# Half B's events stand one expert later in the last mixture's first half, and that mixture starts nine scan half steps earlier

## The chip, the cores and the metric

One Trainium2 chip, all eight cores. Each core works on one batch row of 512 tokens by 128 features with the same program; the cores exchange nothing. The metric is the device time in microseconds of the slowest core.

## The reference

Four layers, each added to its input after a layer norm: an attention layer, a mixture of eight experts, a spiking layer, and the same mixture again. Cut to the two that the change touches:

```
def lif_step(v, x_t):                     # a spiking neuron, step after step along the tokens
    v = v + (x_t - v) * 0.5
    s = spike(v - 1.0)
    return v * (1.0 - s), s
...
x1 = layernorm(residual + attn_out, ln1_g, ln1_b)
s1 = lif_scan(x1 @ W1.T + b1)             # 512 hidden features, scanned over the tokens
ffn_out = lif_scan(s1 @ W2.T + b2)        # 128 features, scanned over the tokens
x = x + layernorm(x1 + ffn_out, ln2_g, ln2_b)
...
ew, ei = jax.lax.top_k(scores, 2); ew = softmax(ew)
for e in range(8):                        # the mixture: all experts on all tokens
    h = jax.nn.silu(xt @ W1[e]) * (xt @ W3[e])
    out = out + combine[:, e:e + 1] * (h @ W2[e])
```

## The kernel before

Every engine's program is written out by hand in one order; a semaphore stands wherever an engine needs another's result. The 512 tokens are cut into half A (the first 256) and half B. A1, B1, A2 and B2 are the first and second mixture on half A and on half B; A2 needs all of half A's spiking layer, B2 all of half B's.

A mixture works through eight experts `e` with two chunks `c` each. TensorE (PE) does twelve up products for each expert (`up_a` is chunk 0, `up_b` chunk 1; L307 to L309, and L406 to L410 for the first chunk of a half), ScalarE (ACT) a silu for each chunk (L692), VectorE (DVE) the product `hidden` (L1143), PE the down product of the expert before (L428). For A2 the scaling is ACT's (`weighed`, L721) and the adding PE's (L440); for B2 both are DVE's (L1158). Between these, a table on each engine says what else is done at which place: the key `(4, 1)` means behind chunk 1 of expert 4, the key `4` behind everything of expert 4. Half B's spiking layer runs in those places of A2, its "events".

The hidden scan of the spiking layer is cut into 16 segments of 16 tokens on DVE, each with 26 steps of warming up. A step is two instructions, called half steps here: L1202 adds the input, L1212 resets. That makes 83 half steps for half B: those of the warming steps write the small tile `warm_u`, the later ones a strided part of `experts_f`. `meanwhile(n)` and `go_on(chain, n)` issue the next n of them. `ffn_b_end` issues what is left and then L1306, which writes the spikes `f_spike`. From there half B goes: PE's product `ffn_out` (L555), a check by an exact scan on DVE (four L1238, L1321), the output scan `out_check` (L1331, L1232, L1238, L1265, L1269), a count of mismatches on PE (L491, in `count_ffn` and `count_out`), `g_tokens` (L577, L578), the reading of the count (ACT L747), a tiny product (L590, in `g_proved`) that releases `g_stats` on DVE (L1007, L1012, L1344), then `x3_stats` (L1353, L1007, L1012), a reciprocal root on GpSimd (POOL L850, L852), `norm_in(B2)` (L1019), the transposes `features(B2)` on PE (L313) and the split into `x_hi` (ACT L697) and `x_lo` (DVE L1105). Half A has gone through the same chain just before A2, with half B's scan steps strewn into its DVE work, and PE fills its waits there with products on zeros (`keep_warm(n)`, L319, n times).

Of the kernel before, what the change touches and what calls it, by code (L numbers as in the profile page):

```python
# [26 lines left out]
def build_program(nc, dram):  # L27
# [38 lines left out]
    with ctx:  # L66
# [156 lines left out]
        A, B = 0, 1  # L223
        UNITS = [Unit(m * HALVES + h, m, h) for m in range(MOES) for h in range(HALVES)]
        A1, B1, A2, B2 = UNITS
# [76 lines left out]
        def _(pe):  # L302
# [8 lines left out]
            def transposes(bank, src, tiles):  # L311
                for n, j in enumerate(tiles):
                    last = transpose(bank[:, n * P:(n + 1) * P], src[:, j], ident)  # L313
                return last
# [141 lines left out]
            def features(u):  # L456

                h = of_half[u.half]
                pe.wait_ge(h.resn_done, u.moe + 1)
                if u is B1:  # L460
                    pe.wait_ge(of_half[A].lo_done, 1)
                transposes(side0, resn, tiles_of(u.half)).then_inc(h.xT_ps, 1)

            def mixture(u, before, beside):

                for e in range(E):
                    for c in range(CHUNKS):
                        up(u, e, c)
                        if before and (e, c) == (0, 0):
                            down(before, E - 1)  # L470
                        beside.get((e, c), nothing)()
                    if e == 1:
                        router(u)
                        beside.get((e, CHUNKS), nothing)()
                    if e:
                        down(u, e - 1)
                        if e > 1 and u in ASIDE:
                            add(u, e - 2)
                    beside.get(e, nothing)()
# [18 lines left out]
            def count_ffn(h):  # L498
                count_wrong(BEHIND, h, range(FCH), 2, last=False)

            def count_out(h):
                count_wrong(BEHIND, h, (FCH,), 3)
# [56 lines left out]
            def ffn_out(h):  # L559
                to = of_half[h]  # L560
                pe.wait_ge(to.spiked, 1)
                if h == A:
                    pe.wait_ge(s.lif2_split, 1)
                    pe.wait_ge(of_half[B].x1n_done, 1)
                else:
                    pe.wait_ge(of_half[A].lo_done, MOES)
                lif2(h, to.lif2_ps)

            def g_tokens(h):

                pe.wait_ge(s.twice_done, 1)
                pe.wait_ge(of_half[h].wrong_found, 3)
                if h == B:
                    pe.wait_ge(of_half[A].lo_done, MOES)
                for n, j in enumerate(tiles_of(h)):
                    where, t = side0[:, n * P:(n + 1) * P], slice(j * P, (j + 1) * P)
                    mm(where, x1T[:, t], ident, start=True, stop=False)  # L577
                    mm(where, d_spike[:, 0, t], twice[:], start=False, stop=True)  # L578

            def g_proved(h):  # L580

                no, to = check_no(BEHIND, h), of_half[h]
                pe.wait_ge(s.wrong_read, no + 1)
                count = pe.value_load(wrong_count[0:1, no:no + 1].bitcast(i32))
                with pe.If(count > 0):
                    pe.wait_ge(to.redone_f, 1)
                    lif2(h, to.redone_ps)
                    pe.wait_ge(to.proved, BEHIND + 1)
                    g_tokens(h)
                mm(side2[:, 0:1], warmer[:, 0:P], warmer[:, 0:1], start=True, stop=True).then_inc(to.g_ps, 1)  # L590
# [34 lines left out]
            features(A2)  # L625
            keep_warm(3)

            mixture(A2, None, {(4, 1): lambda: ffn_out(B),
                               5: lambda: (count_ffn(B), count_out(B), g_tokens(B)), (6, 0): lambda: g_proved(B),
                               7: lambda: features(B2)})  # L630
            down(A2, E - 1)
            add(A2, E - 2)
            mixture(B2, None, {(0, 0): lambda: add(A2, E - 1)})
# [4 lines left out]
        def _(act):  # L638
# [90 lines left out]
            def mixture(u, beside):  # L729
                for e in range(E):  # L730
                    for c in range(CHUNKS):
                        silu_of(u, e, c)
                        beside.get((e, c), nothing)()
                    if e == 1:
                        top_weights(u, beside.get((e, CHUNKS), nothing))
                        beside.get((e, CHUNKS + 1), nothing)()
                    if u in ASIDE and e:
                        weigh(u, e - 1)
                    beside.get(e, nothing)()
                if weighed_aside(u) == E:  # L740
                    weigh(u, E - 1)
# [7 lines left out]
            def count_behind(h):  # L749
                read_count(BEHIND, h)  # L750
                no, to = check_no(BEHIND, h), of_half[h]
                act.wait_ge(s.wrong_read, no + 1)
                count = act.value_load(wrong_count[0:1, no:no + 1].bitcast(i32))
                with act.If(count > 0):

                    act.wait_ge(to.redone_ps, 1)
                    fill_out(h, to.redone_d)
# [34 lines left out]
            def ffn_keep(h):  # L792

                act.wait_ge(of_half[h].spiked, 1)
                activation(f_keep[:, :, h * HN + 1:(h + 1) * HN + 1], f_spike[:, :, span(h)], ACT.Copy,
                           scale=-HALF, bias=HALF).then_inc(of_half[h].kept, 1)
# [4 lines left out]
            def out_fill(h):  # L801
                to = of_half[h]
                act.wait_ge(to.lif2_ps, 1)
                fill_out(h, to.d_filled)
# [13 lines left out]
            out_fill(A)  # L818
            count_behind(A)
            features(A2)  # L820
            mixture(A2, {(4, 1): lambda: ffn_keep(B), 4: lambda: out_fill(B), 5: lambda: count_behind(B),
                               7: lambda: features(B2)})
            mixture(B2, {(0, 0): lambda: copy_sum(A2, moe_out[1])})

# [161 lines left out]
        def _(dve):  # L986
# [13 lines left out]
            def meanwhile(steps=1):  # L1000

                for chain in running:
                    go_on(chain, steps)
# [158 lines left out]
            def mixture(u, before, beside):  # L1162

                for e in range(E):
                    for c in range(CHUNKS):
                        gate_product(u, e, c)
                        if (e, c) != (1, CHUNKS - 1):
                            meanwhile(3)
                        if before and (e, c) == (0, 0):
                            weigh(before, E - 1)  # L1170
                        beside.get((e, c), nothing)()
                    if e == 1:
                        route(u)
                        meanwhile(3)
                    if e and u not in ASIDE:
                        weigh(u, e - 1)
                    beside.get(e, nothing)()
# [130 lines left out]
            def ffn_check(h, between=nothing):  # L1308
                between()
                if h == B:  # L1310

                    dve.wait_ge(of_half[A].proved, ffn.check + 1)
                meanwhile(2)
                dve.wait_ge(of_half[h].kept, 1)
                dve.wait_ge(of_half[h].f_filled, 2 * FCH)
                for c in range(FCH):
                    ins = st.did(scan(ffn, h, c))
                    meanwhile()
                st.settle(ins)
                count_room(ffn, h)  # L1320
                v.scalar_tensor_tensor(mismatch[:, 0:FCH], f_u[:, :, span(h)], V_TH, f_spike[:, :, span(h)],  # L1321
                                       ALU.is_ge, ALU.not_equal).then_inc(of_half[h].wrong_found, 1)
                meanwhile()

            def out_check(h):

                dve.wait_ge(of_half[h].d_filled, 1)
                if h == B:

                    dve.wait_ge(of_half[A].proved, BEHIND + 1)  # L1330
                ins = st.did(v.tensor_tensor_scan(d_u[:, 0, span(h)], all_half[:], d_in[:, 0, span(h)],  # L1331
                                                  d_u[:, 0, HN - 1:HN] if h else 0.0, ALU.mult, ALU.add))
                meanwhile()
                st.settle(ins)
                rescan(out, h)
                check(out, h, mismatch[:, FCH:FCH + 1])
# [58 lines left out]
            go_on(ffn_a)  # L1395
            ffn_spikes(A)
            ffn_check(A, lambda: running.append(ffn_b))
            meanwhile(8)
            out_check(A)
            meanwhile(11)  # L1400
            g_stats(A)
            meanwhile(2)
            x3_stats(A)
# [6 lines left out]
            def ffn_b_end():  # L1410
# [1 line left out]
                running.clear()  # L1412
                ffn_spikes(B)

            mixture(A2, None, {(3, 1): ffn_b_end, 4: lambda: (ffn_check(B), out_check(B)), 5: lambda: g_stats(B),
                               6: lambda: x3_stats(B)})
            norm_in(B2)
            split_in(B2)
            mixture(B2, None, {})
# [52 lines left out]
```

## Time and profile before

| | before |
|---|---|
| three runs, us | 194.71, 195.20, 195.68 (median 195.2) |
| the profiled execution, us | 194.87 |
| its slowest core's span, us | 193.1 (core 5; the others 191.7 to 192.5) |
| around the span, us | 1.77 |
| PE, DVE, ACT, POOL busy, of the span | 81%, 78%, 34%, 14% |
| chain that ended last, by engine | DVE 44%, PE 43%, issue 6%, ACT 4%, POOL 2% |

The span is from the first to the last instruction of a core, and the device time is 1.77 us more than the longest of them. The trace has every core's instructions, with times from that core's own start. A2 takes core 5's time from 136.3 us to 168.5 us, B2 from there to the end. Busy shares are means over stages: what counts here is which wait ends last at the start of A2 and at the start of B2.

### The profile page before, as it was taken

The page shows a single profiled execution, that of the slowest core. Times are in us where ns is not written, and L with a number is a line of the kernel's source. Part 1 is how long each engine was busy: PE and PEld are TensorE (multiplying, and loading weights), DVE is VectorE, ACT ScalarE, POOL GpSimd, SP SyncE. Part 2 cuts the span into 40 slices and gives each one's busy share as a digit, 9 for nine tenths or more (in the row PEclk, how much of TensorE's full clock was granted, in tenths as well). Part 3 has the DMA queues.
Part 4 walks back from the last instruction along what each step waited for, and adds up shares of the span by engine and source line. Part 5 has one row for each costly group of instructions (what it writes and reads, how often), then busy time and mean ns, then how long its engine had stood idle before and what let it go on. Part 6 is the DMA issues. An engine that isn't in the chain of part 4 may idle for free.

```text
span 193.1 us, 3231 instructions; the slowest of 8 cores (191.7 to 193.1 us)
## 1 busy us (share of the span) xinstructions
PE 156.3 (81%) x1027; PEld 122.7 (64%) x1027; DVE 151.6 (78%) x632; ACT 65.6 (34%) x180; POOL 27.2 (14%) x58
## 2 busy tenths in 40 slices
PE   7799999999899998681029963586889869999992
PEld 2557779998899974440003542242689759899992
DVE  0796588666689999898999998999988896447662
ACT  3269233333364431226000055000344532553330
POOL 4605840800300002110000100003000001100000
PEclk9999999999999999999556998599999996999999
DMA  4996000000000000000000000000000000000000
GB/s 95 306 354 239 3 2 0 3 2 0 0 3 2 0 3 0 3 0 0 0 0 2 0 3 0 0 0 0 0 5 2 0 0 5 0 27 3 2 0 27
DMA packets 2818, 5.27 MB, mean 27 GB/s; under 512 B 368, under 2 KB 1648, under 8 KB 2672
## 3 DMA queue, kind: packets, MB, share of 16 engines
q1 hardware_dynamic: 2800, 5.06, 8.5%
q8 instruction: 8, 0.13, 0.3%
q14 instruction: 10, 0.08, 0.1%
HBM read 4.80 MB, written 0.26 MB: 26 GB/s over the span
## 4 chain that ended last, share of the span: by engine, by line
DVE 44%; PE 43%; issue 6%; ACT 4%; POOL 2%; POOLq 0%; DVEq 0%; ACTq 0%
DVE seg_v L1212 11%; PE down_bank L428 10%; DVE warm_u L1202 7%; PE down_bank L319 6%; DVE hidden L1143 4%; DVE experts_f L1202 3%; PE up_b L307 3%; DVE rkv_u L1202 2%; PE up_a L307 2%; PE up_b L309 2%; PE up_b L308 2%; DVE experts_f L1238 2%; PE up_a L308 2%; PE up_a L309 2%; PE side L313 2%
## 5 line engine op out<-in xcount | busy, mean ns | idle before, releaser
L319 PE MATMUL down_bank<-warmer 128*128 128x512 bf16 x124 | 35.2, 430 | 13.9 <-DVE rkv_u L1202 12.6
L428 PE MATMUL down_bank<-down_w,hidden 128*128 128x128 f32 x256 | 34.9, 280 | 1.9 <-DVE acc L1158 1.1
L428 PEld LDWEIGHTS down_bank<-down_w,hidden 128*128 128x128 f32 x256 | 31.8, 194 | 3.2 <-issue 3.0
L319 PEld LDWEIGHTS down_bank<-warmer 128*128 128x128 bf16 x124 | 12.8, 108 | 29.7 <-DVE rkv_u L1202 13.0
L1212 DVE SCALAR_TENSOR_TENSOR seg_v<-warm_u 128x64 f32<-128x64 f32 (+2 forms) x106 | 20.9, 213 | 1.0
L692 ACT ACTIVATE silu<-up_a 128x256 f32<-128x256 f32 x32 | 12.3, 385 | 22.8 <-PE up_a L309 18.8
L307 PE MATMUL up_a<-x_hi,experts_lo 128*128 128x256 f32 x56 | 19.0, 340 | 0.8 <-DVE hidden L1143 0.8
L307 PE MATMUL up_b<-x_hi,experts_lo 128*128 128x256 f32 x64 | 19.0, 296 | 0.5 <-DVE hidden L1143 0.4
L309 PE MATMUL up_b<-x_lo,experts_hi 128*128 128x256 f32 x64 | 18.2, 285 | 0.0
L308 PE MATMUL up_b<-x_hi,experts_hi 128*128 128x256 f32 x64 | 18.2, 285 | 0.0
L1143 DVE TENSOR_TENSOR hidden<-silu,up_a 128x256 f32<-128x256 f32 x32 | 13.4, 418 | 5.6 <-ACT silu L692 5.5
L1143 DVE TENSOR_TENSOR hidden<-silu,up_b 128x256 f32<-128x256 f32 x32 | 13.3, 417 | 4.4 <-ACT silu L692 4.4
L692 ACT ACTIVATE silu<-up_b 128x256 f32<-128x256 f32 x32 | 12.3, 386 | 11.8 <-PE up_b L309 11.1
L308 PE MATMUL up_a<-x_hi,experts_hi 128*128 128x256 f32 x56 | 16.0, 286 | 0.0
L309 PE MATMUL up_a<-x_lo,experts_hi 128*128 128x256 f32 x56 | 16.0, 285 | 0.0
L721 ACT ACTIVATE weighted<-down_bank,comb 128x128 f32<-128x128 f32 x30 | 9.4, 365 | 13.0 <-PE down_bank L428 13.0
L307 PEld LDWEIGHTS up_b<-x_hi,experts_lo 128*128 128x128 f32 x64 | 12.3, 193 | 1.0 <-DVE hidden L1143 0.9
L308 PEld LDWEIGHTS up_b<-x_hi,experts_hi 128*128 128x128 f32 x64 | 12.4, 193 | 0.0
L309 PEld LDWEIGHTS up_b<-x_lo,experts_hi 128*128 128x128 f32 x64 | 12.3, 193 | 0.0
L307 PEld LDWEIGHTS up_a<-x_hi,experts_lo 128*128 128x128 f32 x56 | 10.7, 192 | 1.6 <-DVE hidden L1143 0.8
L1202 DVE SCALAR_TENSOR_TENSOR warm_u<-seg_v,f_steps 128x64 f32<-128x64 f32 x50 | 10.9, 219 | 0.5
L1158 DVE SCALAR_TENSOR_TENSOR acc<-down_bank,comb,acc 128x128 f32<-128x128 f32 x24 | 7.3, 347 | 5.0 <-PE down_bank L428 5.0
(232 smaller groups left out, 295.9 us busy)
## 6 DMA issues: line engine op xcount, KB each, us to landing
experts_f<-in_experts SPq DMA_DIRECT2D x4, 512.0 KB, 8.3
down_w<-in_down SPq DMA_DIRECT2D x1, 1024.0 KB, 10.5
x_tok<-in_x SPq DMA_DIRECT2D x1, 256.0 KB, 3.8
attn_w<-in_attn_w SPq DMA_DIRECT2D x1, 256.0 KB, 5.2
rkvo_w<-in_rkvo SPq DMA_DIRECT2D x1, 256.0 KB, 10.2
lif_w<-in_lif_w SPq DMA_DIRECT2D x1, 256.0 KB, 10.6
lif_f<-in_lif_w SPq DMA_DIRECT2D x1, 256.0 KB, 11.3
out_x<-moe_out SPq DMA_DIRECT2D x2, 128.0 KB, 1.9
```

The lines of the kernel that those rows point to most:

```text
L307: mm(out, w_lo, m_hi, start=True, stop=False)
L308: mm(out, w_hi, m_hi, start=False, stop=False)
L309: return mm(out, w_hi, m_lo, start=False, stop=True)
L313: last = transpose(bank[:, n * P:(n + 1) * P], src[:, j], ident)
L319: mm(bank[:], warmer[:, 0:P], warmer[:], start=True, stop=True)
L428: last = mm(down_bank[:, at * C:(at + 1) * C], hidden[:, e % 2, c, j * P:(j + 1) * P], down_w[:, e, c], start=(c == 0), stop=(c == CHUNKS ...
L692: activation(silu[:, c, span(u.half)], up_banks[c][0][:, 0:HN], ACT.Silu).then_inc(s.silu_done, 1)
L721: last = activation(weighted[:, e % 2, at], down_bank[:, at * C:(at + 1) * C], ACT.Copy, scale=comb[:, j, e:e + 1])
L1143: v.tensor_tensor(hidden[:, e % 2, c, span(u.half)], silu[:, c, span(u.half)], up_banks[c][1][:, 0:HN], ALU.mult).then_inc(s.gated, 1)
L1158: ins = v.scalar_tensor_tensor(target[:, j], down_bank[:, at * C:(at + 1) * C], comb[:, j, e:e + 1], source[:, j], ALU.mult, ALU.add)
L1202: done[n] = chain.did(v.scalar_tensor_tensor(u_i, seg_v[h][:, c:d, 0:count], HALF, x_i, ALU.mult, ALU.add))
L1212: done[n] = chain.did(v.scalar_tensor_tensor(seg_v[h][:, c:d, 0:count], u_i, V_TH, u_i, ALU.is_lt, ALU.mult))
```

## The change

No instruction is added or removed on any engine. Ahead of A2, `out_check(A)` stands six half steps of half B's scan earlier on DVE, and `g_stats(A)` three more; the nine half steps are issued inside A2. On PE, ACT and DVE every event of half B stands one expert later in A2 (`x3_stats(B)` behind expert 7 now). `features(B2)` on PE is written behind the mixture and no longer as the event `7` of it.

```
@@ tensor engine
-            mixture(A2, None, {(4, 1): lambda: ffn_out(B),
-                               5: lambda: (count_ffn(B), count_out(B), g_tokens(B)), (6, 0): lambda: g_proved(B),
-                               7: lambda: features(B2)})
+            mixture(A2, None, {(5, 1): lambda: ffn_out(B),
+                               6: lambda: (count_ffn(B), count_out(B), g_tokens(B)), (7, 0): lambda: g_proved(B)})
+            features(B2)
             down(A2, E - 1)
             add(A2, E - 2)
@@ scalar engine
-            mixture(A2, {(4, 1): lambda: ffn_keep(B), 4: lambda: out_fill(B), 5: lambda: count_behind(B),
+            mixture(A2, {(5, 1): lambda: ffn_keep(B), 5: lambda: out_fill(B), 6: lambda: count_behind(B),
                                7: lambda: features(B2)})
@@ vector engine
             ffn_check(A, lambda: running.append(ffn_b))
+            meanwhile(2)
+            out_check(A)
             meanwhile(8)
-            out_check(A)
-            meanwhile(11)
             g_stats(A)
...
-            mixture(A2, None, {(3, 1): ffn_b_end, 4: lambda: (ffn_check(B), out_check(B)), 5: lambda: g_stats(B),
-                               6: lambda: x3_stats(B)})
+            mixture(A2, None, {(4, 1): ffn_b_end, 5: lambda: (ffn_check(B), out_check(B)), 6: lambda: g_stats(B),
+                               7: lambda: x3_stats(B)})
```

On PE before the change, from half B's small product L590 in A2 on (`side2<-warmer`): the rest of expert 6, and behind it expert 7.

```order
L590 MATMUL side2<-warmer 128x1
L307 MATMUL up_b1<-x_hi,experts_lo 128x256
L308 MATMUL up_b1<-x_hi,experts_hi 128x256
L309 MATMUL up_b1<-x_lo,experts_hi 128x256
L307 MATMUL up_b3<-x_hi,experts_lo 128x256
L308 MATMUL up_b3<-x_hi,experts_hi 128x256
L309 MATMUL up_b3<-x_lo,experts_hi 128x256
L428 MATMUL down_bank<-down_w,hidden 128x128 x4
L440 MATMUL side1<-weighted,consts 128x256
L307 MATMUL up_a1<-x_hi,experts_lo 128x256
L308 MATMUL up_a1<-x_hi,experts_hi 128x256
L309 MATMUL up_a1<-x_lo,experts_hi 128x256
```

On PE with the change, from the same product on: the rest of expert 7, and behind it half B's transposes L313.

```order
L590 MATMUL side2<-warmer 128x1
L307 MATMUL up_b1<-x_hi,experts_lo 128x256
L308 MATMUL up_b1<-x_hi,experts_hi 128x256
L309 MATMUL up_b1<-x_lo,experts_hi 128x256
L307 MATMUL up_b3<-x_hi,experts_lo 128x256
L308 MATMUL up_b3<-x_hi,experts_hi 128x256
L309 MATMUL up_b3<-x_lo,experts_hi 128x256
L428 MATMUL down_bank<-down_w,hidden 128x128 x4
L440 MATMUL side1<-weighted,consts 128x256
L313 MATMUL side0<-consts,resn 128x128 x2
```

Between L590 and L313 one expert's twelve up products, down product (L428) and addition (L440) are gone; they stand ahead of `ffn_out(B)` (L555) now. The neighbours of L313 itself are the same.

On DVE, the end of half B's chain as a difference: its last statistics, its norm (`resn`) and its split (`x_lo`).

```order
 L1007 BN_STATS ln_res_stats<-res 128x6 x2
 L1012 BN_AGGR ln_res_mv<-ln_res_stats 128x2 x2
-L1143 TENSOR_TENSOR hidden<-silu,up_a 128x256
-L1143 TENSOR_TENSOR hidden<-silu,up_b 128x256
 L1019 TENSOR_SCALAR resn<-res,ln_res_mv,ln_res_rstd 128x128 x2
 L1105 TENSOR_TENSOR x_lo<-side,x_hi 128x256
```

The two products of expert 7 no longer stand between the statistics and the norm; they stand ahead of `x3_stats(B)`, where those of expert 6 stood.

## Rows read from the trace of the kernel before

**Rows 1.** All cores: span and mean granted TensorE clock.

```profile
core 5: 193.1 us, clock 0.938
core 6: 192.5 us, clock 0.933
```

**Rows 2.** PE's timeline, core 5, ahead of A2: start, us, line, idle before.

```profile
127.34 0.27 PE L491 MATMUL side<-mismatch,ones_b 128*1 128x256 bf16 x1 [0.57 <-DVE mismatch L1269]
128.99 0.18 PE L590 MATMUL side<-warmer 128*128 128x1 bf16 x1
135.32 0.44 PE L313 MATMUL side<-consts,resn 128*128 128x128 f32 x2 [1.82 <-DVE resn L1019]
```

**Rows 3.** DVE's timeline, core 5, the same stretch.

```profile
127.72 0.22 DVE L1202 SCALAR_TENSOR_TENSOR warm_u<-seg_v,f_steps 128x64 f32<-128x64 f32 x1
127.98 0.23 DVE L1212 SCALAR_TENSOR_TENSOR seg_v<-warm_u 128x64 f32<-128x64 f32 x1
...
130.19 0.49 DVE L1007 BATCH_NORM_STATS2 ln_g_stats<-side 128x6 f32<-128x128 f32 x2
```

**Rows 4.** Timeline of core 6, the same stretch.

```profile
128.32 0.37 PE L491 MATMUL side<-mismatch,ones_b 128*1 128x256 bf16 x1
130.24 0.17 PE L590 MATMUL side<-warmer 128*128 128x1 bf16 x1
130.82 0.29 DVE L1007 BATCH_NORM_STATS2 ln_g_stats<-side 128x6 f32<-128x128 f32 x1
```

**Rows 5.** PE's timeline, core 5: first products of experts 3 and 4 of A2.

```profile
145.89 0.47 PE L307 MATMUL up_a<-x_hi,experts_lo 128*128 128x256 f32 x1
...
148.63 0.47 PE L307 MATMUL up_a<-x_hi,experts_lo 128*128 128x256 f32 x1
```

**Rows 6.** DVE's timeline, core 5, early in A2.

```profile
139.79 0.27 DVE L1202 SCALAR_TENSOR_TENSOR experts_f<-seg_v,f_steps 128x64 f32<-128x64 f32 x1
140.09 0.27 DVE L1212 SCALAR_TENSOR_TENSOR seg_v<-experts_f 128x64 f32<-128x64 f32 x1
...
144.40 0.42 DVE L1143 TENSOR_TENSOR hidden<-silu,up_a 128x256 f32<-128x256 f32 x1 [0.22 <-ACT silu L692]
```

**Rows 7.** Timelines of PE and DVE, core 0: A2's first product, and its end.

```profile
136.18 0.36 PE L406 MATMUL up_a<-x_hi,experts_lo 128*128 128x256 f32 x1
...
160.20 0.18 PE L590 MATMUL side<-warmer 128*128 128x1 bf16 x1
...
160.43 0.50 DVE L1007 BATCH_NORM_STATS2 ln_g_stats<-side 128x6 f32<-128x128 f32 x2 [1.31 <-PE side L590]
...
161.92 0.60 PE L440 MATMUL side<-weighted,consts 128*128 128x256 f32 x2
...
165.11 0.60 DVE L1019 TENSOR_SCALAR resn<-res,ln_res_mv,ln_res_rstd 128x128 f32<-128x128 f32 x2 [0.51 <-POOL ln_res_rstd L852]
...
165.77 0.44 PE L313 MATMUL side<-consts,resn 128*128 128x128 f32 x2 [0.40 <-DVE resn L1019]
...
167.18 0.47 PE L406 MATMUL up_a<-x_hi,experts_lo 128*128 128x256 f32 x1
```

**Rows 8.** PE's timeline, core 5: A2's first product, a wait inside, B2's first product.

```profile
136.32 0.36 PE L406 MATMUL up_a<-x_hi,experts_lo 128*128 128x256 f32 x1
...
158.67 0.27 PE L491 MATMUL side<-mismatch,ones_b 128*1 128x256 bf16 x1 [1.54 <-DVE mismatch L1269]
...
168.55 0.47 PE L406 MATMUL up_a<-x_hi,experts_lo 128*128 128x256 f32 x1
```

**Rows 9.** Windows, core 5: stretch, its length, busy time of PE, PEld, DVE, ACT, POOL, then PE's clock.

```profile
159.80:163.10 3.30, 3.30 (x17) 3.21 (x17) 1.92 (x8) 0.77 (x2) 0.93 (x2) 0.50 0.03 7
```

**Rows 10.** PE's timeline, core 0: the longest wait ahead of A2.

```profile
122.66 0.60 PE L491 MATMUL side<-mismatch,ones_b 128*1 128x256 bf16 x4 [3.74 <-DVE mismatch L1321]
```

**Rows 11.** Windows, core 0, around it.

```profile
119.00:122.60 3.60, 0.00 (x0) 0.00 (x0) 3.60 (x10) 0.43 (x1) 0.00 (x0) 1.00 0.00 0
123.40:126.60 3.20, 3.20 (x9) 1.03 (x7) 3.03 (x13) 0.00 (x0) 0.00 (x0) 0.50 0.00 0
```

## The prediction, made before the changed kernel was run

> **What bounds the kernel now.** I looked at the cores first. Core 5 is the slowest at 193.1 us, core 6 has 192.5 [rows 1]; the device time of this execution is 194.87 us, 1.77 more than core 5's span, and the median of the three runs shown, 195.2, is 0.33 above it. I make the sum against 194.87 and add 0.33 at the end.
>
> Then I read the timelines at two places. The first is the way into A2: half A's tail on DVE, which feeds `features(A2)`. On core 5 DVE starts `g_stats(A)` at 130.19 [rows 3], though PE's releasing product L590 had started at 128.99 [rows 2]; DVE is late because it issues half steps. A2's transposes on PE then wait 1.82 us for DVE [rows 2]. So DVE bounds this stretch, by about a microsecond only.
>
> The second is the way into B2, read on core 0, where nothing disturbs it. L590 starts at 160.20, DVE's `g_stats(B)` follows 0.23 later, DVE's norm L1019 at 165.11 after waiting 0.51 for POOL's root, PE's transposes L313 at 165.77 after waiting 0.40 for that norm, and B2's first product at 167.18 [rows 7]. Half B's chain therefore sets the start of B2, not A2's arithmetic: PE has finished expert 7 and stands still for it. From L590 to B2's first product it is 167.18 - 160.20 = 6.98 us. The reader should see that this chain has no slack, and that expert 7 is the cover PE has while it runs.
>
> **The change part by part.** *A2 starts sooner.* Nine half steps go from ahead of `g_stats(A)`; one is 0.26 us (127.72 to 127.98 [rows 3]), so DVE alone would be 9 x 0.26 = 2.34 us sooner. But then it waits for L590, which stands behind PE's fillers (`keep_warm(9)`, `keep_warm(3)`) and the two counts. On core 5 PE waited 0.57 us for the output check [rows 2], which is now there in time (it is six half steps, 1.56 us, sooner), so L590 moves by 0.57. DVE needs 0.23 behind it [rows 7], so it had 130.19 - 128.99 - 0.23 = 0.97 to spare: core 5 gains 0.57 + 0.97 = 1.54. On core 6 PE goes from the fillers into the count L491 without any wait, and the spare is 130.82 - 130.24 - 0.23 = 0.35 [rows 4]: it gains 0.35. The bounds are 0.35 and 2.34; I use each core's own value. The 20 fillers behind L590 start with it and, as A2's transposes waited 1.82 us [rows 2] before, still end before these are due: no cost; uncovered they would give back whatever of the gain is over 1.82.
>
> *Cheaper half steps early in A2.* The chain is nine steps behind, so nine half steps on `warm_u` at 0.26 stand there in place of nine on `experts_f` at 0.30 (139.79 to 140.09). DVE has its first wait in A2 at 144.40 [rows 6], so up to there it sets the pace, and A2 gains up to 9 x 0.04 = 0.36 us more. Bounds 0 and 0.36; I take 0.36, as no wait stands before.
>
> *Half B's chain.* Its events keep their neighbours on PE, ACT and DVE but stand one expert later, and an expert is 148.63 - 145.89 = 2.74 us [rows 5] where PE works without a stop. The last six half steps and L1306 are issued behind expert 4 instead of 3; what follows, the exact scan, the output scan, the counts, is the same work in the same order, and so is the stretch from L590 on: DVE does expert 7's two products where it did expert 6's, and the two it used to do during POOL's root are gone, but that place had 0.51 us of idle anyway [rows 7]. So B2's first product moves, against A2's start, by the whole 2.74; against the clock by 2.74 - 0.36 - the first gain: core 5 by +0.84, core 6 by 2.74 - 0.36 - 0.35 = +2.03.
>
> The work taken out from between L590 and L313 gives PE nothing: it comes sooner, and PE then waits. Before, expert 7 filled that time. Now PE is done at about 161.92 + 0.60 in core 0's time and the norm still comes for 165.77 [rows 7]: a wait of some 3.3 us where 0.40 was. Behind it on PE stand `down(A2, 7)`, the last two additions and all of B2; ACT's `x_hi` and DVE's first product wait for them in turn.
>
> *`features(B2)`* is written elsewhere, but L313 keeps its neighbours on PE, and ACT's event 7 stays: nothing. POOL's list is the same, and SP's store of A2's half comes with A2's sum under all of B2: nothing.
>
> *The clock after the wait.* Core 5 shows what PE's clock can do: after a wait of 1.54 us [rows 8] it was granted 0.50, the 1.2 GHz level, for over three microseconds of full work [rows 9]. From A2's first product to B2's it took 168.55 - 136.32 = 32.23 us [rows 8], core 0, whose clock stayed at full, 167.18 - 136.18 = 31.00 [rows 7]: the price is 1.23 us. Seven of eight cores passed that same wait of 1.5 us at full clock, so after 1.5 us a fall is the exception. A wait of 3.74 us stands ahead of A2 on core 0 [rows 10]; there the clock was full during it and fell to 0.50 just behind it, for at least 3.2 us [rows 11]. The new wait of 3.3 us is nearer to that one. The bounds are 0 and 1.23; I take 1.23, since transposes, `down(A2, 7)` and B2's first products follow each other on PE with nothing to wait for that could hide it.
>
> The Trainium skill (TensorE: Matmul & The Clock Gate, section "Part 1: The HAM clock gate") says that the lower clock is the default and that activity lifts it. By that rule an idle engine starts B2 slow and the 1.23 belongs to the sum; by the wait of 1.54 us alone, which seven cores passed unharmed, it would not.
>
> *The sum.* The slowest core becomes one like core 6: 192.5 + 2.03 + 1.23 = 195.76, which is 2.66 over 193.1. The device time is 194.87 + 2.66 = 197.5 against this execution, 197.8 against the median. Core 5, without its own fall (193.1 - 1.23) and with the terms above, comes to 193.94 and is no longer the slowest.
>
> **The rivals.** *No fall of the clock.* All else as above: 192.5 + 2.03 = 194.53, so +1.43, 196.6 against the median. For it: seven cores of eight at the shorter wait. Against it: rows 10 and 11.
>
> *Both waits slow PE.* The wait inside A2 [rows 8] stays, one expert later, and a core may fall there and again at B2: 195.76 + 1.23 = 196.99, +3.89, 199.1. For it: with eight cores, the unluckiest counts. Against it: one in eight fell there, and a slow PE in expert 7 shortens the next wait.
>
> *The gain arrives in full.* If L590 came as early as DVE (a shorter way through PE's fillers on every core) and the clock held, the chain would move by 2.74 - 0.36 - 2.34 = +0.04: no change, 195.2. Against it: L590 on core 6 follows PE's work with no wait that the change could take away [rows 4].
>
> *Faster.* If PE's own work set the start of B2, B2 would follow A2: core 6 at 192.5 - 0.35 - 0.36 = 191.79, core 5 (with a fall inside A2) at 193.1 - 1.90 = 191.20, so -1.31, 193.9. That decides from the point where half B's chain has 2.03 us to spare at L313. PE's wait there is 0.40 on core 0 [rows 7], so it has none. Nor does the change fail to do what it says: DVE's and PE's lists have moved as described, except for `features(B2)`.
>
> **How the numbers follow.** The forecast gets 0.62, no fall 0.15, both falls 0.10, the full gain 0.09, faster 0.04. The likeliest time is 197.8. The range must reach to the two neighbours, 196.6 and 199.1. Below, I take 0.4 more, a third of the way to the best mix of these terms, a slowest core that gains 1.54 and keeps its clock (192.5 + 0.84 = 193.34, +0.24, 195.4): 196.2 to 199.1. A measurement of this kernel tells about 0.5%, 1.0 us, from no change. Slower by more than that: 0.62 + 0.15 + 0.10 = 0.87; within it 0.09; faster 0.04.
>
> **What would show it.** In the changed kernel's trace: A2's first product 0.3 to 1.6 us sooner; DVE waiting at `g_stats(A)` for L590; half B's L590 in A2 2.4 us later against A2's first product; PE waiting 3 us or more at L313 in place of 0.40; a granted clock of 0.50 in the first microseconds of B2; B2 itself as long as before. I am wrong if L313 waits no longer than before, or if half B's `f_spike` (L1306) comes less than 2 us later against A2's first product, since DVE could then have used its idle time in A2.

## The result, and the profile after

The changed kernel is slower: 199.95 us, the median of 199.38, 199.91, 200.0 and a disturbed 210.53 that the ratio leaves out, against 195.44 beside it. The ratio is 1.0213 [1.0179, 1.0247]; here and below ratios are against the kernel before, with a 95% interval in brackets. Run again later it gave 1.0236 [1.0207, 1.0266]. That is the forecast direction, but 0.85 us above the forecast range.

The spans of the profiled execution, of the slowest core and of the fastest, to be held against [rows 1]:

```profile
core 2: 198.2 us, clock 0.922
core 4: 193.6 us, clock 0.955
```

PE's timeline of core 2 (start, us, line, idle before): A2's first product, half B's spiking product, L590, the transposes, B2's first product. They answer to [rows 7].

```profile
137.59 0.36 PE L406 MATMUL up_a<-x_hi,experts_lo 128*128 128x256 f32 x1
...
155.66 1.48 PE L555 MATMUL side<-f_spike,lif_part 128*128 128x256 bf16 x12 [1.61 <-DVE f_spike L1306]
...
164.96 0.18 PE L590 MATMUL side<-warmer 128*128 128x1 bf16 x1
...
170.53 0.56 PE L313 MATMUL side<-consts,resn 128*128 128x128 f32 x2 [3.26 <-DVE resn L1019]
...
173.09 0.78 PE L406 MATMUL up_a<-x_hi,experts_lo 128*128 128x256 f32 x1
```

L590 now comes 27.37 us behind A2's first product (24.02 in [rows 7]). PE waits 3.26 at L313 (0.40 there), and B2 starts 8.13 us behind L590 (6.98 there). The first product takes 0.78 where it took 0.47: the clock is low. The same two places on core 4, the one core whose clock held:

```profile
162.05 0.18 PE L590 MATMUL side<-warmer 128*128 128x1 bf16 x1
...
167.62 0.44 PE L313 MATMUL side<-consts,resn 128*128 128x128 f32 x2 [3.25 <-DVE resn L1019]
...
169.04 0.47 PE L406 MATMUL up_a<-x_hi,experts_lo 128*128 128x256 f32 x1
```

It waits as long, and B2 follows L590 by 6.99. The windows behind the wait (columns as in [rows 9]: behind the five engines stands the granted clock), core 2 first, then core 4:

```profile
171.00:174.00 3.00, 3.00 (x14) 2.82 (x14) 0.43 (x1) 1.01 (x3) 0.00 (x0) 0.50 0.00 0
```

```profile
168.00:172.00 4.00, 4.00 (x32) 3.81 (x31) 1.27 (x3) 2.50 (x7) 0.00 (x0) 1.00 0.02 6
```

All cores by stage, from the starts of the same instructions. t0 is half A's last exact scan (DVE L1321), the last instruction ahead of everything that the change touches:

| us | before, core 0 | after, core 2 | after, core 4 | after, the other six |
|---|---|---|---|---|
| t0 to A2's first product | 14.80 | 14.28 | 12.47 | 13.36 to 14.51 |
| A2 to the spikes L1306 | 13.96 | 17.32 | 17.32 | 17.33 to 17.36 |
| A2 to L590 | 24.02 | 27.37 | 27.37 | 27.40 to 27.42; cores 0 and 3 27.83 to 27.89 |
| wait at L313 | 0.40 | 3.26 | 3.25 | 3.24 to 3.25; cores 0 and 3 2.2 |
| L590 to B2's first product | 6.98 | 8.13 | 6.99 | 7.87 to 8.26 |
| B2 to its last sum L1158 | 21.64 | 22.12 | 21.67 | 21.73 to 22.38 |

The two rows at the end give the price of the clock behind L313: 1.35 to 1.68 us on seven cores (over 6.98 and 21.65), nothing on core 4.

### The profile page after: what moved, and what is told of

Read it like the earlier page. It is cut to its first block, busy times and chain, and to the rows that moved or that the text cites. A ratio compares the mean times of both kernels' runs of the same rounds, so it can differ in the third digit from the quotient of the medians.

```text
span 198.2 us, 3231 instructions; the slowest of 8 cores (193.6 to 198.2 us)
## 1 busy us (share of the span) xinstructions
PE 159.8 (81%) x1027; PEld 124.1 (63%) x1027; DVE 153.3 (77%) x632; ACT 65.7 (33%) x180; POOL 28.2 (14%) x58
## 4 chain that ended last, share of the span: by engine, by line
DVE 45%; PE 41%; issue 6%; ACT 3%; POOL 2%; POOLq 1%; DVEq 0%; ACTq 0%
PE down_bank L428 10%; DVE seg_v L1212 9%; PE down_bank L319 7%; DVE warm_u L1202 5%; DVE hidden L1143 4%; DVE experts_f L1202 3%; DVE rkv_u L1202 2%; PE up_a L307 2%; PE up_b L307 2%; PE up_b L309 2%; PE up_b L308 2%; PE up_a L309 2%; PE up_a L308 2%; DVE experts_f L1238 2%; DVE experts_lo L1032 2%
## 5 line engine op out<-in xcount | busy, mean ns | idle before, releaser
L319 PE MATMUL down_bank<-warmer 128*128 128x512 bf16 x124 | 36.8, 445 | 13.9 <-DVE rkv_u L1202 12.6
L428 PE MATMUL down_bank<-down_w,hidden 128*128 128x128 f32 x256 | 35.3, 282 | 1.6 <-DVE acc L1158 1.1
L428 PEld LDWEIGHTS down_bank<-down_w,hidden 128*128 128x128 f32 x256 | 32.1, 196 | 2.7 <-issue 2.5
L1158 DVE SCALAR_TENSOR_TENSOR acc<-down_bank,comb,acc 128x128 f32<-128x128 f32 x24 | 7.3, 346 | 5.0 <-PE down_bank L428 5.0
```

Of the source, the lines that this page charges most:

```text
L319: mm(bank[:], warmer[:, 0:P], warmer[:], start=True, stop=True)
L428: last = mm(down_bank[:, at * C:(at + 1) * C], hidden[:, e % 2, c, j * P:(j + 1) * P], down_w[:, e, c], start=(c == 0), stop=(c == CHUNKS ...
L1158: ins = v.scalar_tensor_tensor(target[:, j], down_bank[:, at * C:(at + 1) * C], comb[:, j, e:e + 1], source[:, j], ALU.mult, ALU.add)
```

## The experiments

**Theory.** From t0 to half B's spikes DVE works through a fixed list. L1306 comes later by whatever waits or is put ahead of it, and sooner only by steps placed in idle time; when A2 starts does not matter to it. From the spikes on half B's chain sets L590 and B2, and PE's long wait at the end lowers its clock. **Rivals.** An earlier A2 is worth its time; the late events alone cost what was measured; the clock has no part, the wait does it all.

**Steps alone.** Of the change only the nine half steps ahead of A2; events at their old places.

```
             ffn_check(A, ...)
-            meanwhile(8)
+            meanwhile(2)
             out_check(A)
-            meanwhile(11)
+            meanwhile(8)
             g_stats(A)
```

> Only the nine half steps are moved behind the start of A2; every event of half B stays at its old place. Theory (DVE is the bound from half A's tail to half B's spikes, so any wait it is given there is lost): A2 starts sooner by 0.3 to 2.3 us against half A's mismatch as in the changed kernel, but half B's spikes come later on the clock by the 0.8 to 1.8 us that DVE waits at g_stats(A); PE waits about 3 us instead of 0.65 at L555, L590 comes 0.8 to 1.8 us later, PE's wait at L313 stays near 0.40; with a fall of PE's clock at L555 on some cores 1 to 3 us slower, ratio 1.005 to 1.015. Rival (only the place of the events costs): A2's earlier start is a gain here, ratio 0.993 to 1.000.

Measured: 1.0139 [1.0107, 1.0171], in the expected range and outside the rival's. A2 starts sooner on every core, by 1.31 on core 0 (13.49 behind t0). The nine steps now lie behind expert 3: the spikes come 16.38 behind A2 (13.96 before), and PE waits for them. DVE, which had steps to issue at that time, waits for L590 ahead of A2. DVE's timeline of core 0, then PE's:

```profile
129.28 0.50 DVE L1007 BATCH_NORM_STATS2 ln_g_stats<-side 128x6 f32<-128x128 f32 x2 [0.94 <-PE side L590]
```

```profile
135.41 0.36 PE L406 MATMUL up_a<-x_hi,experts_lo 128*128 128x256 f32 x1
...
152.54 1.48 PE L555 MATMUL side<-f_spike,lif_part 128*128 128x256 bf16 x12 [3.42 <-DVE f_spike L1306]
```

From t0 the spikes come at 13.49 + 16.38 = 29.87, before at 14.80 + 13.96 = 28.76: 1.11 later, near to DVE's new wait of 0.94. On core 3, the only one whose A2 started the full 2.34 sooner, they come at 12.46 + 16.39 = 28.85, as before. So an earlier A2 in itself gains nothing for them, and DVE's wait is lost. The clock has a part in this time, too: at the wait of 3.42 at L555 it fell on six cores, and on four of these L590 comes 27.32 to 27.46 behind A2, but 26.43 on core 0, whose clock held.

**Events alone.** The other part: each event one expert later on PE, ACT and DVE, `features(B2)` moved, steps as before.

```
-            mixture(A2, None, {(3, 1): ffn_b_end, 4: lambda: (ffn_check(B), out_check(B)), 5: lambda: g_stats(B),
-                               6: lambda: x3_stats(B)})
+            mixture(A2, None, {(4, 1): ffn_b_end, 5: lambda: (ffn_check(B), out_check(B)), 6: lambda: g_stats(B),
+                               7: lambda: x3_stats(B)})
```

> Only the events of half B are moved one expert later; the half steps stay ahead of A2. Theory: the scan ends within expert 4 (no half step is left over), so half B's spikes come 2.74 - 0.9 = 1.8 us later against A2's first product, not 2.74; PE's wait at L555 shrinks to about 0; PE waits 3.25 us at L313 and its clock falls at the start of B2 on most cores for 1.4 to 1.7 us; +3.3 us, ratio 1.017. Rival (one expert's place on PE is what counts, 2.74, plus the clock): spikes 2.7 us later, +4.3 us, ratio 1.022.

Measured: 1.0191 [1.0135, 1.0247], with the expected 1.017 as well as the rival's 1.022 in the interval. The spikes come only 0.90 behind their old place (14.86 behind A2), half of what I had expected. Core 2's DVE, then its PE:

```profile
151.50 0.41 DVE L1143 TENSOR_TENSOR hidden<-silu,up_b 128x256 f32<-128x256 f32 x1
151.83 0.69 DVE L1306 TENSOR_SCALAR f_spike<-experts_f 128x1024 bf16<-128x1024 f32 x1
```

```profile
153.60 1.48 PE L555 MATMUL side<-f_spike,lif_part 128*128 128x256 bf16 x12
```

No half step is left between expert 4's second product and L1306, where six stood behind expert 3 before; the one expert more has places for them. L555 waits for nothing now: PE is the late one, so here its list and not the spikes sets half B's chain. L555 starts 16.63 behind A2 on core 2 (14.72 before, on core 0), and L590 comes at 26.07. The clock of seven cores fell inside A2, behind a wait of 1.68 for the output check L491, and that of seven at L313, where PE waited on every core (1.69 to 3.25). For the spikes the two parts add up: 16.38 - 13.96 = 2.42 (core 0 with the steps alone) and 0.90 make 3.32, against 17.32 - 13.96 = 3.36 with both. The times do not add up (1.4% and 1.9% alone, 2.1% to 2.4% together), as each part also brings waits and falls of its own. In time the events alone cost about what the whole change does, so that rival is not ruled out by it. That the steps have their part is shown by the spikes, and below by the runs that give three of them back.

**Fillers ahead of B2's transposes.** The changed kernel, with 14 products on zeros in PE's last wait.

```
+            keep_warm(14, side2)
             features(B2)
```

> The changed kernel with 14 filler products ahead of half B's transposes on PE, into a bank that nothing else uses then. Theory: the fall of the clock at B2 comes from PE's 3.25 us wait: it is gone, L590 to B2's first product is 6.98 us again and B2 takes 21.65 us, 1.4 to 1.7 us less than the changed kernel on the cores that fell; ratio 1.013 to 1.014. Rival (the wait is not what slows B2, or fillers delay the transposes): ratio 1.021 or more, L590 to B2 stays at 7.9 to 8.3 us.

Measured: 1.0137 [1.0076, 1.0197], as expected. Core 2's PE:

```profile
163.73 3.19 PE L319 MATMUL side<-warmer 128*128 128x512 bf16 x14
...
167.14 0.44 PE L313 MATMUL side<-consts,resn 128*128 128x128 f32 x2 [0.22 <-DVE resn L1020]
...
168.55 0.47 PE L406 MATMUL up_a<-x_hi,experts_lo 128*128 128x256 f32 x1
```

The norm comes no sooner, but B2 follows L590 by 6.98 and takes 21.65 on seven cores; core 0's clock fell inside A2 instead. So the wait and the clock are two costs, and by the middles of the two intervals 1.0213 - 1.0137 = 0.8%, some 1.5 us, is the clock's. That is an estimate, as the two intervals just overlap.

**Three steps in idle time.** The changed kernel, with three half steps at places early in A2 where DVE waits for a silu.

```
-            mixture(A2, None, {(4, 1): ffn_b_end, ...
+            mixture(A2, None, {1: meanwhile, (2, 1): meanwhile, (3, 1): meanwhile, (4, 1): ffn_b_end, ...
```

> The changed kernel with three of the half steps left for expert 4 put where DVE idles in A2 (behind experts 1, 2 and 3). Theory: six instead of nine half steps are left behind expert 4's second product; half B's spikes come 16.4 us after A2's first product instead of 17.34, PE's wait at L555 falls from 1.63 to about 0.7, L590 comes 0.9 us sooner; ratio 1.016. Rival (PE's place of the events bounds it): spikes sooner, L590 and the time unchanged, ratio 1.021.

Measured: 1.0164 [1.0097, 1.0232], an interval that holds the expected 1.016 and the rival's 1.021, so the trace has to tell. The spikes come 16.37 behind A2, 0.95 sooner than in the changed kernel (3 x 0.30 = 0.90); L555 waits 0.66 as it did before, and L590 comes at 26.43. At L313 every core waits 3.25, as before this edit, yet the clock fell on four cores only.

**g_stats(A) later.** The changed kernel with three half steps back ahead of `g_stats(A)`.

```
-            meanwhile(8)
+            meanwhile(11)
             g_stats(A)
```

> The changed kernel with three of the nine half steps back ahead of g_stats(A), in the time that DVE waits there for L590 (0.8 to 1.8 us on all cores but one). Theory: A2 starts as early as in the changed kernel on the cores that waited, six half steps instead of nine are left behind expert 4, half B's spikes come 16.4 us after A2's first product instead of 17.34, L590 26.4 instead of 27.4; ratio 1.016. Rival (the earlier start of A2 is what counts, the steps are hidden): no change against the changed kernel, 1.021.

Measured: 1.0137 [1.0109, 1.0166], below the rival's 1.021. A2 starts as early as with the change (13.34 to 14.46 behind t0), since L590 holds it, and the spikes come 16.47 behind A2 instead of 17.34. The three steps fill a wait that was lost: 0.87 us back at no cost, as the theory has it.

**Before, with two steps in idle time.**

```
-            mixture(A2, None, {(3, 1): ffn_b_end, ...
+            mixture(A2, None, {1: meanwhile, (2, 1): meanwhile, (3, 1): ffn_b_end, ...
```

> The kernel before, with two of half B's half steps put where DVE idles in A2 (0.22 us ahead of expert 2's first product and 0.35 ahead of expert 3's); one is left over behind expert 3 instead of three. Theory (DVE sets half B's spikes and their chain sets B2): spikes 13.4 us after A2's first product instead of 13.96, L590 23.45 instead of 24.02, PE's wait at L313 still 0.40, 0.5 us faster, ratio 0.997. Rival (PE's own products set the start of B2): L590 sooner, L313's wait gone, time unchanged, 1.000.

Measured: 0.9951 [0.9925, 0.9978], faster than both kernels. PE of core 0:

```profile
137.05 0.36 PE L406 MATMUL up_a<-x_hi,experts_lo 128*128 128x256 f32 x1
...
151.12 1.48 PE L555 MATMUL side<-f_spike,lif_part 128*128 128x256 bf16 x12
...
160.42 0.18 PE L590 MATMUL side<-warmer 128*128 128x1 bf16 x1
...
165.99 0.44 PE L313 MATMUL side<-consts,resn 128*128 128x128 f32 x2 [0.40 <-DVE resn L1019]
```

The wait at L555 (0.66) is gone, L590 comes 23.37 behind A2 (24.02 before), and all that follows moves with it.

**The same, and fillers at the count.** Also six products on zeros in PE's wait of 1.54 inside A2.

```
-                               5: lambda: (count_ffn(B), count_out(B), g_tokens(B)), ...
+                               5: lambda: (count_ffn(B), pe.wait_ge(of_half[B].d_filled, 1), keep_warm(6, side0),
+                                           count_out(B), g_tokens(B)), ...
```

> The kernel before with the two half steps in DVE's idle time and six filler products in PE's wait of 1.54 us for half B's output check. Theory: as with the two steps alone, and PE's clock never falls inside A2 or at B2, which it did on one core of eight before at a price of 1.23 us: each core gains 0.5, the slowest of eight up to 1.2 more; ratio 0.991 to 0.997. Rival (fillers delay the count, or the clock was not at fault): 0.998 to 1.003.

Measured: 0.9949 [0.9927, 0.9970]. No core's clock fell behind that wait in the profile (core 1's did without the fillers); at A2's very start the clock was low on core 5 here, and on three cores without them. The time is the one without fillers within the interval, so it lies in the expected range by the half steps, and the part expected of the clock is not shown.

**Events one expert earlier.** The opposite of the change, steps as before: DVE's keys (2, 1), 3, 4, 5, and those of PE and ACT likewise, except `features(B2)`, which stays at 7.

```
-            mixture(A2, None, {(3, 1): ffn_b_end, 4: lambda: (ffn_check(B), out_check(B)), 5: lambda: g_stats(B), ...
+            mixture(A2, None, {(2, 1): ffn_b_end, 3: lambda: (ffn_check(B), out_check(B)), 4: lambda: g_stats(B), ...
```

> The kernel before with every event of half B one expert EARLIER in A2, half steps unchanged. Theory: nine half steps are left behind expert 2 instead of three behind expert 3; PE waits 1.6 us at L555 instead of 0.65, L590 comes 22.3 us after A2's first product instead of 24.0, PE then has two experts to do, its wait at L313 is gone and its own products set the start of B2, 31.1 us after A2's first product as against 31.0: no change, ratio 0.999 to 1.004, against +2.1% for one expert later. Rival (each expert's place is worth 2.7 us both ways): ratio 0.986.

Measured: 1.0070 [1.0046, 1.0093], slower than I expected. PE of core 3:

```profile
150.34 1.48 PE L555 MATMUL side<-f_spike,lif_part 128*128 128x256 bf16 x12 [2.55 <-DVE f_spike L1306]
...
167.40 0.38 PE L313 MATMUL side<-consts,resn 128*128 128x128 f32 x2
```

The spikes come only 0.86 sooner, since the steps that lose their place pile up ahead of them, and PE loses 2.55 at L555. At L313 it waits no more: PE's own work is the bound, and B2 starts 23.16 + 9.50 = 32.66 behind A2, where 31.00 was. So the events of the kernel before stand near the point at which the two bounds meet.

**Three steps in idle time, and the fillers.** Both mends together on the changed kernel.

> The changed kernel with both: three of the half steps in DVE's idle time in A2, and 14 fillers on PE ahead of half B's transposes. Theory (the miss of the prediction is three half steps too many behind expert 4 and a dearer fall of the clock, and the rest is the one expert): L590 26.4 us after A2's first product, 6.98 to B2, B2 21.65; each core is slower than before by 26.43 - 24.02 = 2.4 less its earlier start of 0.3 to 1.5; ratio 1.007 to 1.010. Rival (something else in the changed kernel is slow, too): 1.013 or more.

Measured: 1.0120 [1.0095, 1.0146], between the expected 1.007 to 1.010 and the rival's 1.013, with an interval that reaches into both. Here all cores agree: L590 26.41 to 26.47 behind A2, 0.23 of wait, 6.98 to B2, 21.65 for it. The mean span over the cores is 1.4 us above that of the kernel before (193.44 against 192.01), that of the slowest core 1.9 (194.67 against 192.76). What is left is what DVE loses ahead of A2: on core 5, whose DVE waits 1.77 for L590 there, half B's L590 comes 14.31 + 26.43 = 40.74 behind t0, before 14.80 + 24.02 = 38.82. On core 3, whose DVE did not wait, it comes at 12.47 + 26.48 = 38.95, as before within 0.13.

## Why the prediction missed, step by step

**Right.** The start of A2 in its bounds: cores gained 0.29 to 2.33 where 0.35 to 2.34 were the bounds, and on seven of them DVE waits for L590 at `g_stats(A)`; the slowest core gained little, 0.52. The wait at L313 was 3.25 (forecast "some 3.3 us"), no trace shows a cost of `features(B2)`, and the clock was at 0.50 behind the wait. "Faster" fell with that wait: half B's chain had nothing to spare.

**Not right was each core's own gain.** Core 5 gained 0.48 and not 1.54, as its L590 came 7.97 behind t0 (7.47 before) and not 0.57 sooner. What a core gained went with PE's clock from t0 to L590: granted 1.00 on core 4, 0.76 on cores 0, 1 and 7, 0.56 to 0.59 on cores 2, 3, 5 and 6, with L590 at 5.91, at 7.00 to 7.16 and at 7.92 to 8.16. The nine products on zeros ahead of the output check show it, on core 2 first, then on core 4:

```profile
125.53 4.02 PE L319 MATMUL down_bank<-warmer 128*128 128x512 bf16 x9
```

```profile
124.02 2.12 PE L319 MATMUL down_bank<-warmer 128*128 128x512 bf16 x9
```

The low clock adds 4.02 - 2.12 = 1.90 to PE's own fillers, about what DVE waits for L590 on core 2 (1.72) and not on core 4. That the change is cheaper with fewer of them is likely, but no run was made on it.

**The step that failed** is the one on half B's chain: "The last six half steps and L1306 are issued behind expert 4 instead of 3", and from it "B2's first product moves, against A2's start, by the whole 2.74". Not six half steps are left there but nine: nine more came into A2, and one more expert has places for six, three behind each chunk. DVE's groups of lines between the second product and L1306, first of before (core 0, expert 3), then of after (core 2, expert 4):

```profile
L1212 DVE SCALAR_TENSOR_TENSOR seg_v<-experts_f 128x64 f32<-128x64 f32 x3 | 0.8, 272 | 0.1
L1202 DVE SCALAR_TENSOR_TENSOR experts_f<-seg_v,f_steps 128x64 f32<-128x64 f32 x3 | 0.8, 271 | 0.1
```

```profile
L1202 DVE SCALAR_TENSOR_TENSOR experts_f<-seg_v,f_steps 128x64 f32<-128x64 f32 x5 | 1.3, 270 | 0.1
L1212 DVE SCALAR_TENSOR_TENSOR seg_v<-experts_f 128x64 f32<-128x64 f32 x4 | 1.1, 271 | 0.1
```

Three more at 0.30 are 0.90. The term was 2.74 - 0.36 = 2.38; with them it is 3.28, and core 2 measured 27.37 - 24.03 = 3.34, core 6 of before being the one that the sum was made on. The 0.36 for cheaper half steps was 0.33: expert 4's first product comes 11.96 behind A2's on core 2, before 12.29. Core 4 shows the step without the clock. It met both conditions of "the gain arrives in full", half A's L590 early enough for DVE and a clock that held, and by that rival B2 should start 0.04 later. From t0 it starts at 12.47 + 27.37 + 6.99 = 46.83, before at 14.80 + 24.02 + 6.98 = 45.80, which is 1.03 later; the three half steps are 0.90 of that.

The shorter way to the same number is the theory of the experiments, counted from t0: the spikes come at 28.77 before and at 14.28 + 17.32 = 31.60 on core 2. Of these 2.83 us, 1.72 are DVE's wait for L590:

```profile
131.45 0.50 DVE L1007 BATCH_NORM_STATS2 ln_g_stats<-side 128x6 f32<-128x128 f32 x2 [1.72 <-PE side L590]
```

The rest, 1.11, is about what expert 4's two products take (0.42 each, and 0.40 of waiting for the first one's silu), which now stand ahead of L1306. On core 4, whose DVE did not wait for L590, the spikes come at 12.47 + 17.32 = 29.79, only 1.02 later than before.

**The clock's term was mis-sized.** I took 1.23 from core 5's fall inside A2; behind L313 it cost core 2 1.15 up to B2 and 0.47 inside it, 1.6 in all. That the clock would fall was right on seven of eight cores. The Trainium skill (TensorE: Matmul & The Clock Gate, section "Part 1: The HAM clock gate") has the lower clock as the default that activity lifts; the trace agrees on those seven. Core 4, with the same wait of 3.25 and the full clock behind it, shows that the outcome is not fixed by the wait's length alone. The rival "both waits slow PE" did happen, on cores 0 and 3, whose clock fell in expert 7 too. As that rival said, a slow PE shortens the next wait (2.2): from A2's first product to the end the two falls cost core 0 0.68 more than core 1's one (27.89 + 8.26 + 22.05 against 27.41 + 8.25 + 21.86), not 1.23, and neither core was the slowest. In the repeated run one core, 6, fell at both places, and it was the slowest (197.9).

**The slowest core.** The terms on core 2 against core 6 of before: the start of A2 -0.52, its chain +3.34, L590 to B2 +1.14, B2 +0.46, in sum +4.42 where I had 3.26 (2.03 and 1.23). The difference of 1.16 is +0.96 in the chain, -0.17 in the first gain and +0.37 in the clock. Another 1.16 lies ahead of all that the change touches: core 2's t0 is 123.31, core 6's of before 122.15. Of this, 0.85 arises between 74 and 98 us, while the cores run the same lists. Core 2's clock had fallen there (columns as above), where the other seven cores were granted 1.00:

```profile
82.00:85.70 3.70, 3.70 (x13) 2.08 (x13) 2.53 (x13) 0.00 (x0) 1.64 (x4) 0.54 0.01 2
```

Core 4 of the run with the events alone has such a fall and a late t0 as well (123.46). The same fall stands in the run of the kernel before with idle steps and fillers, whose lists ahead of A2 are unchanged: core 4 was granted 0.50 from 80.3 to 83.7 us and lost 0.83 between 74 and 98 us against the same core 6 of before. So the fall does not come with the change, and the 1.16 does not belong to its price. The repeated measurement says the same: had the late core made part of the loss, 1.015 or less was expected of it, and it gave 1.0236, with 3.8 us more in the mean over the cores and 4.6 in the slowest.

## What to carry to other kernels

When work is moved along a list, count what the new place still holds and not only what is moved: a step pushed past a full place ends up ahead of the very instruction that others wait for. On the engine that bounds a stretch, ask for each edit whether it fills idle time or makes some: two half steps in idle time (0.995) did more than an early start of the next stage, which was paid with a wait on that engine. Price a new wait of PE twice, its length and the clock behind it, and on eight cores by the unluckiest.

## What the runs showed of the hardware

Behind the wait at L313 (3.25 us, 2.2 on cores whose clock had already fallen) the clock was low on seven cores with the change, on four with three steps placed in idle time, and on none where 14 products on zeros filled it. Behind the wait of 1.54 us inside A2 it fell on one core before and on two after; behind one of 1.68 at the same place, with the events alone, on seven. A fall at L313 cost 1.35 to 1.68 us in the profiled execution, up to 2.8 in the repeated run. Core 4 alone was spared in both runs of the changed kernel, other cores in the runs of other edits.
